# Exponentials of the third head left in PSUM for VectorE's multiply, and a wider ring of score banks, in the two-pass attention of an eight-core kernel

**Profiler page.** The page is one execution under the profiler, slowest core; times in us unless marked ns, Lnnn a source line. Parts: engine busy times, 40 slices in busy tenths (PEclk is TensorE's granted clock), DMA queues, the critical chain, the costliest instruction groups (busy, mean ns, idle before and its releaser), DMA issues. The chain is left out here.

```text
span 871.0 us, 11558 instructions; the slowest of 8 cores (857.6 to 871.0 us)
## 1 busy us (share of the span) xinstructions
PE 733.9 (84%) x3941; PEld 398.2 (46%) x3941; DVE 598.7 (69%) x1373; ACT 495.8 (57%) x765; POOL 341.0 (39%) x261
## 2 busy tenths in 40 slices
PE   2747679998768989989988788777998899999986
PEld 1312234433233666447563222125766466665455
DVE  5657999989765594215695599866874966665364
ACT  3776146678523644466743488864873345456575
POOL 3910569999701004400003101980102355645510
PEclk9859899999869899999997699996997999999999
DMA  5473283230000300000008748202000000000000
GB/s 138 136 135 52 61 191 108 90 117 9 1 0 1 114 2 0 1 0 1 1 2 252 202 92 262 45 4 83 1 0 2 0 1 2 2 1 1 1 1 12
DMA packets 34690, 46.27 MB, mean 53 GB/s; under 512 B 6681, under 2 KB 27163, under 8 KB 33870
## 3 DMA queue, kind: packets, MB, share of 16 engines
q1 hardware_dynamic: 32789, 43.94, 19.2%
q10 hardware_dynamic: 1844, 1.60, 0.6%
HBM read 36.75 MB, written 7.73 MB: 51 GB/s over the span
## 5 line engine op out<-in xcount | busy, mean ns | idle before, releaser
L1472 POOL TENSOR_TENSOR l0aa_e<-l0aa_e,l0aa_et 128x1024 f32<-128x1024 f32 (+1 forms) x53 | 112.5, 2151 | 18.3 <-DMA l0aa_et<-l0a_table 13.0
L2644 POOL TENSOR_TENSOR l1b_total<-l1b_total,l1b_e 128x448 f32<-128x448 f32 (+6 forms) x105 | 73.9, 733 | 55.1 <-ACT l1b_e L2790 54.7
L3391 ACT ACTIVATE l1aa_e<-l1aa_e 128x1280 f32<-128x1280 f32 (+1 forms) x64 | 71.7, 1158 | 14.0 <-DVE l1aa_e L3424 9.7
L1290 DVE TENSOR_REDUCE l0a_low<-l0aa_pP 128x8 f32<-128x1024 f32 x62 | 73.5, 1219 | 8.0 <-PE l0aa_pP L1284 7.1
L1606 ACT ACTIVATE l0aa_e<-l0aa_pS 128x512 f32<-128x512 f32 x108 | 60.6, 593 | 23.0 <-PE l0aa_pS L1513 14.0
L139 POOL TENSOR_TENSOR ahead_ln_rstd<-ahead_ln_var_eps,minus_half 128x4 f32<-128x4 f32 x6 | 6.5, 1081 | 135.5 <-DVE ahead_ln_var_eps L82 135.5
L2790 ACT ACTIVATE l1b_e<-l1b_bank 128x512 f32<-128x512 f32 x56 | 33.1, 592 | 40.7 <-DVE l1b_bank L2702 40.5
L3354 PE MATMUL l1aa_pS<-l1a_qs,l1a_ks 128*128 128x512 bf16 x192 | 45.5, 355 | 12.7 <-DVE l1aa_e L3424 6.9
L3424 DVE SCALAR_TENSOR_TENSOR l1aa_e<-l1aa_pS,l1a_ceiling 128x1280 f32<-128x1280 f32 x32 | 45.6, 1485 | 10.7 <-PE l1aa_pS L3354 10.6
L1513 PE MATMUL l0aa_pS<-l0a_qs,l0a_ks 128*128 128x512 bf16 (+2 forms) x192 | 46.9, 331 | 7.1 <-ACT l0aa_e L1606 3.4
L1277 PE MATMUL l0aa_pP<-l0a_ks,l0a_qs 128*128 128x512 bf16 (+3 forms) x166 | 40.6, 351 | 10.3 <-DVE l0a_low L1290 5.4
(11 more groups left out here) (528 smaller groups left out, 1820.7 us busy)
## 6 DMA issues: line engine op xcount, KB each, us to landing
l0aa_et<-l0a_table SPq DMA_DIRECT2D x4, 1536.0 KB, 8.9
l1b_near_q<-n_L_attn_b_near_by_query SPq DMA_DIRECT2D x1, 3072.0 KB, 13.6
l0aa_et<-l0a_table SPq DMA_DIRECT2D x4, 512.0 KB, 9.8
l_w<-in_L_ffn_w SPq DMA_DIRECT2D x2, 1024.0 KB, 8.4
l0a_qs<-l0a_qd SPq DMA_DIRECT2D x4, 384.0 KB
l0a_ks<-l0a_kd SPq DMA_DIRECT2D x4, 384.0 KB
l1a_qs<-l1a_qc SPq DMA_DIRECT2D x8, 192.0 KB
l1a_ks<-l1a_kc SPq DMA_DIRECT2D x4, 384.0 KB
```

Of the source, the lines that this page charges most:

```text
L1290: return nc.vector.tensor_reduce(low, bank.rearrange("p (u t) -> p u t", t=P), AX.X, ALU.min)
L1472: nc.gpsimd.tensor_tensor(es, es, t, ALU.mult).then_inc(multiplied, heads)
L2644: nc.gpsimd.tensor_tensor(rows, rows, e[:, s - 2, at:at + LOCAL - kb * HALF], ALU.add).then_inc(added, 1)
L3391: nc.scalar.activation(es, es, ACT.Exp, scale=1 / ROOT).then_inc(e_done, 1)
```

**Starting point.**

| what | us |
|---|---|
| median of 3 runs | 867.52 |
| the profiled execution's own time | 872.78 |
| its span on the slowest core (core 4) | 871.0 |
| PE busy in the span | 733.9 |
| DVE busy | 598.7 |
| ACT busy | 495.8 |
| POOL busy | 341.0 |

**Task.**

```python
# H = 16 heads of 8
causal_kern = ALPHA * density[:, :, Sq - 1:] * window        # by distance, per head
scores = jnp.take(causal_kern, jnp.maximum(doff, 0), axis=-1)
scores = scores + qm[..., :, None] + km[..., None, :]
scores = scores + MIX * jnp.einsum('bhic,bhjc->bhij', qc, kc) / math.sqrt(CR)
scores = jnp.where(causal, scores, -1000000000.0)
attn = jax.nn.softmax(scores, axis=-1)
ctx = jnp.einsum('bhij,bhjd->bhid', attn, v)
```

**Change tried.** In the shared groups ScalarE writes the exponential of head 2 over its scores in PSUM, VectorE multiplies from there into `e`, directly after the add of the same group (before: one group later), and the bank is free after that multiply. From tile 96 on the scores rotate through seven banks: the three of `pS` and the four halves of `pP`; TensorE then runs up to four tiles ahead instead of two. `in_psum(g)` is true for all 19 shared groups.

```diff
+    WIDE = 24 * QUAD
+    RINGS = [n % RING if n < WIDE else n % (RING + 4) for n in range(N)]
+    BEFORE = [max((m for m in range(n) if RINGS[m] == RINGS[n]), default=None) for n in range(N)]
+    def in_psum(g):
+        return shared(g) and True
+        banks = [b[:] for b in pS] + [b[:, half * GROUP:(half + 1) * GROUP] for b in pP for half in range(2)]
+        scores = [banks[i] for i in RINGS]
...
-                if n >= RING:
-                    g, before = (n - RING) // QUAD, (n - RING) % QUAD
+                if BEFORE[n] is None and n >= RING:
+                    pe.wait_ge(rest_ready, QUADS)
+                    pe.wait_ge(p1_low, tiles_here(QUADS - 1, NT - 1))
+                elif BEFORE[n] is not None:
+                    g, before = BEFORE[n] // QUAD, BEFORE[n] % QUAD
                     if before == ADDED:
                         pe.wait_ge(added, g + 1)
+                    elif before == SHARED and in_psum(g):
+                        pe.wait_ge(multiplied_v, on_vector(g + 1))
                     else:
                         pe.wait_ge(e_done, g * ADDED + before + 1)
...
-            for n in range(RING - 1):
+            def issued(n):
+                return min(N - 1, n + RING - 1 + min(2, max(0, n + RING - WIDE)))
+            for n in range(issued(-1) + 1):
                 second_pass(n)
...
-                if n + RING - 1 < N:
-                    second_pass(n + RING - 1)
+                for m in range(issued(n - 1) + 1, issued(n) + 1):
+                    second_pass(m)
...
-                    nc.scalar.activation(e[:, n % E_SLOTS, :], pS[n % RING][:], ACT.Exp, scale=-1.0).then_inc(e_done, 1)
+                    to = scores[n] if n % QUAD == SHARED and in_psum(n // QUAD) else e[:, n % E_SLOTS, :]
+                    nc.scalar.activation(to, scores[n], ACT.Exp, scale=-1.0).then_inc(e_done, 1)
...
-                es = e[:, (g * QUAD + SHARED) % E_SLOTS, :]
-                es, t = table_of(dve, g * QUAD + SHARED, es)
-                nc.vector.tensor_tensor(es, es, t, ALU.mult).then_inc(multiplied_v, 1)
+                n = g * QUAD + SHARED
+                es, t = table_of(dve, n, e[:, n % E_SLOTS, :])
+                ss = table_of(dve, n, scores[n])[0] if in_psum(g) else es
+                nc.vector.tensor_tensor(es, ss, t, ALU.mult).then_inc(multiplied_v, 1)
...
                 if n % QUAD == ADDED:
                     add_table(n)
+                    if in_psum(n // QUAD):
+                        multiply_table(n // QUAD)
                 before = n // QUAD - 1
-                if n % QUAD == 1 and before >= 0 and shared(before):
+                if n % QUAD == 1 and before >= 0 and shared(before) and not in_psum(before):
                     multiply_table(before)
-            for g in range(QUADS * NB - 1, QUADS * NB):
-                if shared(g):
-                    multiply_table(g)
```

More of the change, by code:

```diff
@@ L1512, in second_pass @@
                 for i, (kb, half, w, at) in enumerate(BANKS[s // QUAD]):
-                    ins = nc.tensor.matmul(pS[n % RING][:, at:at + w], ks[:, slot, j, kb * P:(kb + 1) * P],
+                    ins = nc.tensor.matmul(scores[n][:, at:at + w], ks[:, slot, j, kb * P:(kb + 1) * P],
                                            qs[:, slot, j, half * GROUP:half * GROUP + w], start=(i == 0), stop=True, skip_group_check=True)
                 for at, w in DIAGONAL.get(s // QUAD, ()) if j != ADDED else ():
-                    ins = nc.tensor.matmul(pS[n % RING][:, at:at + w], C["ident16"][:], mask[:, 0:w], start=False, stop=True, skip_group_check=True)
+                    ins = nc.tensor.matmul(scores[n][:, at:at + w], C["ident16"][:], mask[:, 0:w], start=False, stop=True, skip_group_check=True)
                 ins.then_inc(s2_done, 1)
@@ L1626, in add_table @@
                     dve.wait_ge(pv_done, (n - E_SLOTS) // QUAD + 1)
-                ss, t = table_of(dve, n, pS[n % RING][:])
+                ss, t = table_of(dve, n, scores[n])
                 es = table_of(dve, n, e[:, n % E_SLOTS, :])[0]
```

**Outcome.** Slower: a run takes 0.75% more time than it did.

| | before | after |
|---|---|---|
| median of 16 runs each, us | 868.46 | 875.90 |
| after / before, 95% interval | | 1.0075 (1.0048 to 1.0101) |
| span of the profiled execution, slowest core | 871.0 | 876.2 |
| the same, median of its 8 cores | 860.1 | 864.1 |
| first 22 groups (A), median of 8 cores | 77.8 | 90.7 |

The account below looks back on a forecast made before the run. GpSimd was taken to set the tail's pace, with the stage in series with the rest. Gains of 5.2 and about 0.5 us, less 0.4 us, gave 867.5 - 5.3 = 862.2 us, range 858.8 to 866.8 us.

Parts of the forecast that it names:

- each VectorE multiply from SBUF holds it up by 0.42 us: Layer 0 two-pass attention, last 14 groups: each all-SBUF VectorE multiply delays GpSimd about 0.42 us; PSUM operand removes this.
- 2.38 us: Tail of layer 0's two-pass attention: predicted group period after the change, down from 2.78 us towards GpSimd's 2.36 us.
- 13 x 0.40 us: Tail groups of layer 0's two-pass attention: the shorter period was to save 5.2 us in sum.
- 0.5 us at the end: End of the tail: about 0.5 us saved, as the last multiply no longer waits for GpSimd.
- ScalarE's new write to PSUM: Tail: a write without a profile row, beside ScalarE's 2.31 us per group; the period was therefore put at 2.38 us.
- the bank is held up to 1.36 us longer: Five shared groups before the tail and first two tail groups: third head's bank held through add and multiply, 2 x 0.68 us.
- a saving of 2.1 us: Five shared groups before the tail: at most 5 x 0.42 us saved, taken to cancel against the longer bank hold.
- 0.4 us more lost: Layer 0's two-pass attention: a further 0.4 us loss assumed after the saving and the longer bank hold cancel.
- The way in which the forecast was to fail: Seven three-bank groups each pass 1.36 us to GpSimd: 9.5 us lost against 5.7 us gained, kernel 871.3 us.

**Why the prediction was wrong.**

The main cause: on three rotating banks the change lets VectorE's multiply, instead of ScalarE's exponential, give TensorE the third head's bank back, and in the first 22 groups up to 2.35 us of first-pass minima and the add stand ahead of that multiply in VectorE's queue. TensorE stood still in each of the five groups there in which VectorE multiplies the third head (the shared groups), 12.6 us in all on core 4, and these 22 groups went from 77.8 to 90.7 us. The last 14 groups gave back only 4.6 us, and the end of the stage 0.6 us.

- Forecast: in the last 14 groups GpSimd sets the pace, and each VectorE multiply from SBUF holds it up by 0.42 us. Right. With the operand in PSUM the multiply went from 2.25 to 0.69 us and GpSimd's period from 2.78 to 2.33 us; 2.38 us had been put down. The Trainium skill, "SBUF — State Buffer", section "Who interferes with whom", says that a VectorE instruction with two SBUF inputs contends with a GpSimd instruction that reads SBUF, and one with at most one (outside the two-port performance modes) does not. The trace agrees: 2.25 us beside GpSimd with both inputs in SBUF, 0.69 us with one in PSUM.
- Forecast: a gain of 13 x 0.40 us there and 0.5 us at the end, 5.7 us. 5.2 us came. Those groups gave 4.6 us, as two of them are still on three banks and two of their multiplies had met no contention (0.75 and 0.67 us before); with the change in the last 12 groups alone it was 4.9 us. The end gave 0.6 us: GpSimd's next instruction came 2.45 us behind its last multiply instead of 3.04 us.
- Forecast: ScalarE's new write to PSUM, for which there was no row, costs next to nothing. It cost nothing, 597 ns in place in PSUM against 596 ns into SBUF, in the lines of core 4.
- Forecast: in the five shared groups ahead of the last 14 the bank is held up to 1.36 us longer; this and a saving of 2.1 us cancel, with 0.4 us more lost. This is the step that failed. The 1.36 us were the add and the multiply alone. In one of these groups, on core 4, the exponential was done at 125.86 us and the bank free at 128.98 us, 3.1 us later, since VectorE's queue had two minima to do first; over the five groups it was 2.6 to 3.1 us. A stall was then priced as if only the score tile paid for it. But TensorE takes its queue in order: the weighing and the first-pass tiles behind the blocked tile waited too, VectorE ran dry for 2.35 us and GpSimd for 3.35 us. The saving was smaller too: GpSimd's multiplies in the 22 groups took 72.5 us instead of 74.0, 1.5 us less and not 2.1. With the multiply reading SBUF again, at its new place, and TensorE still waiting for it, the 22 groups took 91.6 us, and 83.0 us without that wait; with the multiply in PSUM moved ahead of the add and of one of the minima they took 79.8 us and TensorE waited 4.4 us instead of 12.6. The Trainium skill, "PSUM — Partial Sum Buffer", section "Engine vs sequencer instructions", says that matmuls start and complete in program order; the trace agrees, in that the first-pass tile behind the blocked score tile started only at 130.57 us, though VectorE had read the last first-pass tile out by 127.78 us.
- The way in which the forecast was to fail, seven groups times 1.36 us and 871.3 us, named the right place with too small a price: about (12.9 + 1.5) / 5 = 2.9 us for each of the five groups, with the 1.5 us that GpSimd saved there.
- On core 4 the parts add up: 11.6 us more of GpSimd waiting for exponentials, less 1.6 us by which its multiplies got shorter (74.0 to 72.4 us), is 10.0 us, and its 22 groups grew from 79.2 to 89.1 us, 9.9 us.

Not separated: the clock. In the 89 us from 112 us on, the granted clock of the eight cores was 0.90 to 0.95 after, against 0.98 to 1.00 in the 77 us from 115 us on before. On core 5, with 0.90 the lowest, the matmuls after a stall (L1528 a score tile, L1547 the weighing):

```profile
131.58 0.39 PE L1528 MATMUL l0aa_pS<-l0a_qs,l0a_ks 128*128 128x384 bf16 x2 [2.73 <-DVE l0aa_e L1657]
...
132.12 1.64 PE L1547 MATMUL l0aa_pO<-l0aa_e,l0aa_vh 128*32 128x512 f32 x8
...
134.73 0.63 PE L1528 MATMUL l0aa_pS<-l0a_qs,l0a_ks 128*128 128x384 bf16 x2
```

The same two matmuls that took 0.39 us at the level of 2.4 GHz (granted clock 1.00 from 128.5 to 132.4 us) took 0.63 us a little later, at the level of 1.2 GHz (0.50 from 132.6 to 135.8 us); the engine had stood still for 2.73 us just before the clock fell. Over its own 22 groups a core had 0.98 to 1.00 before and 0.92 to 0.94 after. The three cores at 0.94 needed 89.9 us for them (median), the other five, at 0.92 to 0.93, 90.9 us; in the kernel in which, ahead of the last 14 groups, only the multiply's place was changed, two cores at 0.96 needed 87.9 and 88.2 us and one at 0.92, with the same five long multiplies, 89.7 us. That is about 1 us for 0.02 of clock, so some 3 of the 12.9 us may be the clock, an estimate from these cores. With the multiply ahead of the minima the clock was 0.98 to 1.00 again, so the low clock came with the stalls; no run took the two apart.

**What to carry to other kernels.**

Before a buffer's release is moved from one engine to another, read in the trace what stands ahead of the releasing instruction in its own queue, not only how long it lasts; here 0.68 us of multiply became 2.6 to 3.1 us of a held bank. An engine that waits for that buffer takes everything behind it in its queue along, often the very work that the releasing engine needs next; a few spare buffers, or the release moved to the front of its queue, decide whether the change pays. And a saving in one stretch has to be weighed against the others that the same edit touches, where the queues are filled otherwise: here it gained 4.6 us in one and lost 12.9 us in the other. Kept to the last 12 groups, it gained 4.9 us and lost nothing.

**What the runs showed of the hardware.**

- A VectorE multiply of 128x512 with both inputs in SBUF lasted 2.25 to 2.57 us beside 128x1024 multiplies of GpSimd, where one with an input in PSUM lasted 0.68 us. In the last groups GpSimd for its part lost some 0.45 us to each (2.78 against 2.33 us), less than the 0.68 us that such a multiply lasts undisturbed.
- ScalarE's exponential of 128x512 float32 took 597 ns written over its own PSUM bank, 615 ns over a half of a two-bank buffer, and 596 ns written to SBUF (604 ns from the two-bank buffer): no difference worth placing data for.
- A stall of TensorE of 2.73 us was followed by the low clock level on core 5 (granted clock 0.50 from 132.6 to 135.8 us, the weighing 1.64 us); the same stall on core 4, 2.71 us until 129.03 us, was not (1.00 from 129 to 131 us, the weighing 1.06 us).
